# One order of the expert pages and units of four blocks in place of three epochs and doubles of two blocks

## The chip, the cores and the metric

The kernel runs on one core of a Trainium2 chip. The metric is the device time of one execution in microseconds (us). Engines are named as the profile names them: PE is TensorE (PEld its weight loads), DVE is VectorE, ACT is ScalarE, POOL is GpSimd and SP is SyncE. A q behind a name (SPq, ACTq) is the sequencer that issues register, semaphore and DMA instructions.

## The reference, cut to what matters

Two transformer layers over 2048 tokens of 256 values. The change touches only the last sublayer, a mixture of 160 experts of which each token uses 8:

```python
logits = x @ router_w.T + expert_bias[None, :]
probs = jax.nn.sigmoid(logits)
top_w, top_idx = jax.lax.top_k(probs, TOP_K)                      # 8 of 160
top_w = top_w / (jnp.sum(top_w, axis=-1, keepdims=True) + 1e-09)
top_w = top_w * ROUTED_SCALE
h1 = jax.nn.silu(jnp.einsum('th,eih->eti', x, w_gate))            # 256 -> 128
h1w = h1 * combine.T[:, :, None]
routed = jnp.einsum('eti,ehi->th', h1w, w_down)                   # 128 -> 256
shared = jax.nn.silu(x @ w_gate_shared.T) @ w_down_shared.T
return (routed + shared)
```

All is float32. The 2048 x 8 = 16384 pairs of token and expert are computed one by one and summed with their weights.

## The kernel before, in words

**Up to the experts.** The first layer and the attention parts of the second one take the first 1075 us; tiles of 128 tokens pass through them in order (16 tiles). As each tile is routed, its rows (256 values and the number of the pair, 272 words) are scattered by POOL into `xs_d` in HBM, which is divided in pages of 64 rows of one expert. A page is opened when an expert needs room. There is space for 416 pages, the most that any routing can need.

**The order of pages.** After the last tile `order_pages` sorts the pages and writes two tables in the first partition: `table[0]` with the expert whose weights each place needs (plus 1000 where the place's weights are there already, which makes the DMA's bounds check skip the transfer) and `table[1]` with the page. The sort key is the epoch and then the expert. There are three epochs: pages opened by the first 8 tiles, by the next 4 and by the last 4; their space is 9, 2 and 2 turns of 32 pages. In an epoch each of the 32 slots takes 9 (2, 2) consecutive pages of the sorted list, one each turn, so that a slot loads new weights only where the expert changes, and at the start of an epoch. Weights of one expert are 256 KB.

**The loop.** 416 pages are 208 blocks of two pages (128 rows) and 104 doubles of two blocks. `turn` transposes a double's rows on PE (4 instructions, L983) and DVE copies them (L987); `up` multiplies by the gate weights (16, L998), ACT applies Silu (L1003); `flip` transposes back (2, L1010), DVE copies (L1014); `down` multiplies by the down weights (8, L1023), DVE copies to `y` (L1029) and POOL scatters the rows to `y_d` in HBM in two indirect DMAs (L1033). In one step of the loop PE does down(m-4), flip(m-3), up(m-1), turn(m). DVE also computes the routing weights between (`weigh`, L1043).

**Who issues what.** SP issues, for each two doubles, one register load and 8 DMAs for weights (L894, L897), and one register load and 3 of the 8 DMAs for rows (L950, L953). It waits for down(m-7) before it loads the weights of double m. ACT issues the other 5 DMAs for rows, 6 doubles ahead, with a register load in each double. `xg` holds the rows of 16 doubles, `y` 6 results, the weights 8 doubles.

**The sum over experts.** From double 82 on, tiles 0 to 7 of `y_d` are read back (1 MB each, L1076) on SP's queue, and DVE adds their rows into `X` between the steps of the loop (three instructions in each double, L1094). Tiles 8 to 11 are read near the loop's end, tiles 12 to 15 when every row of `y_d` has landed (L1064). After the loop tiles 8, 9, 11, 12 and 14 are summed on DVE (L1180), tiles 10, 13 and half of 15 on PE by diagonal matrices (L1171), the other half of 15 on DVE (L1184 to L1190). Each tile is stored when it is done.

Of the kernel before, what the change touches and what calls it, by code (L numbers as in the profile page):

```python
# [8 lines left out]
I32 = mybir.dt.int32  # L9
U32 = mybir.dt.uint32  # L10
# [17 lines left out]
DEEP = SLOTS // 4  # L28
AT_ONCE = 2
# [5 lines left out]
EARLY = 2  # L35
EPOCH_KEYS = 256
EPOCHS = ((8, 9), (4, 2), (4, 2))
# [186 lines left out]
def phase2(nc, a, turns, keys_values, routes, rings, sem, bank, X, XN, ident, small, dchain, pool_waits, resident, kT, vv, qs, qb, bg2, sc):  # L224
# [5 lines left out]
    with ph:  # L230
# [52 lines left out]
        jump = sb("jump", [P, EXPERTS])  # L283
# [20 lines left out]
        link(dve.memset(jump[:, :], 1.0))  # L304
        dve.memset(jump[:, EXPERTS - 1:EXPERTS], float(EPOCH_KEYS + 1 - EXPERTS)).then_inc(s_set, 1)
# [13 lines left out]
        for e in (pe, dve, pool):  # L319
            e.wait_ge(s_set, 12)  # L320
# [411 lines left out]
        def count_pages(j):  # L732
            yield 273.00
            few, many = P * TOPK * j // PAGE, (P * TOPK * (j + 1) + EXPERTS * (PAGE - 1)) // PAGE
            ends_epoch = [sum(tiles for tiles, _ in EPOCHS[:n + 1]) - 1 for n in range(len(EPOCHS))]
            mark = ones_e if j == TILES - 1 else jump if j in ends_epoch else owner
            unsure = [c for c in range(CHUNKS) if P * (c + 1) > few and (P * c < many or j in ends_epoch)]
            for n, c in enumerate(unsure):
                last = dve.scalar_tensor_tensor(out=(late[:, :], spot[:, 0, :])[n % 2], in0=ends[j % 2][:, 1:], scalar=page[:, c:c + 1],
                                                in1=mark[:, :], op0=ALU.is_le, op1=ALU.mult, accum_out=counts[:, c, j:j + 1])  # L740
                if n % 2 and c < unsure[-1]:
                    link(last)
            R.done(j, "dve", last, "counted")
            R.wait(dve, "counted", j)

        def order_pages():
# [35 lines left out]
            grid = lambda v, at, turns: v[:, at * SLOTS:(at + turns) * SLOTS].rearrange("o (s t) -> o s t", s=SLOTS)  # L782
            by_turn = lambda v, at, turns: v[:, at * SLOTS:(at + turns) * SLOTS].rearrange("o (t s) -> o s t", s=SLOTS)
            dve.wait_ge(s_pages, 2)
            link(dve.tensor_copy(key, bank[7][0:1, 0:PAGES]))
            link(dve.tensor_scalar(owners, key, PAGE_BITS, EPOCH_KEYS - 1, ALU.logical_shift_right, ALU.bitwise_and))
            link(dve.tensor_tensor(same[:, 1:], owners[:, 1:], owners[:, 0:PAGES - 1], ALU.is_equal))
            at = 0
            for _, turns in EPOCHS:
                dve.tensor_copy(by_turn(table[0], at, turns)[:, :, 0:1], grid(owners, at, turns)[:, :, 0:1])  # L790
                dve.scalar_tensor_tensor(out=by_turn(table[0], at, turns)[:, :, 1:], in0=grid(same, at, turns)[:, :, 1:], scalar=1000.0,
                                         in1=grid(owners, at, turns)[:, :, 1:], op0=ALU.mult, op1=ALU.add)
                for half in range(2):
                    first, some = half * BLOCKS + at * SLOTS // 2, turns * SLOTS // 2
                    last = dve.tensor_scalar(table[1][:, first:first + some].rearrange("o (t d) -> o d t", t=turns),
                                             key[:, at * SLOTS:(at + turns) * SLOTS].rearrange("o (d h t) -> o d h t", h=2, t=turns)[:, :, half, :],
                                             (1 << PAGE_BITS) - 1, None, ALU.bitwise_and)
                at += turns
# [5 lines left out]
            load_weights(nc, a, table, range(EARLY), w, s_w)  # L804
# [86 lines left out]
def load_weights(nc, a, table, doubles, w, s_w):  # L891

    sp, first = nc.sync, 4 * doubles[0]
    _, which = nc.values_load_multi_w_load_instructions(table[0][0:1, first:first + 4 * len(doubles)], engines=[mybir.EngineType.SP])  # L894
    for m in doubles:
        for k in range(4):
            sp.dma_start(w[m % DEEP * 4 + k], a["wexp"][bass.ds(which[4 * m + k - first], 1)].rearrange("a p n -> (a p) n"),  # L897
                         bounds_check="skip_entire_dma").then_inc(s_w[m % DEEP], 16)


def experts(nc, a, sem, bank, ident, table, xs_d, y_d, X, XN, tops, rates, spots, wts, spare, rings, dchain, out):


    flat = lambda v: v.rearrange("p m n -> p (m n)")
    pe, dve, act, pool, sp = nc.tensor, nc.vector, nc.scalar, nc.gpsimd, nc.sync
    UP, FLIP, DOWN, AHEAD, WEIGHED = 1, 3, 4, 6, 9
    FETCHED, RESULTS, HELD = 16, 6, 4
    ex, pT, xw, slot_id, w, xgT, (hidden, h), s_rows, s_table, s_w = rings
    ph = ExitStack()
    with ph:  # L910
# [13 lines left out]
        whole, partial, half_k = (8, 9, 11, 12, 14), (10, 13, TILES - 1), TOPK // 2  # L924
        diagonals = [(t, k) for t in partial for k in range(half_k if t == TILES - 1 else TOPK)]
        room = flat(xw[1][:, :, :]), flat(xw[0][:, :, :])[:, 512 * 3:]
        diag = [buf[:, n * P:(n + 1) * P] for buf in room for n in range(buf.shape[1] // P)]
        by_rows = lambda v: v.rearrange("p (k n) -> p k n", k=TOPK)
        early = [XN[:, 0:8, :], XN[:, 8:16, :], by_rows(flat(spots[:, :, :])[:, 0:TOPK * DIM])]
        final = [by_rows(flat(pT[:, 4 * z:4 * z + 4, :])) for z in range(2)]  # L930
        final += [by_rows(xg[:, 4 * z:4 * z + 4, :, :].rearrange("p d g n -> p (d g n)")[:, 0:TOPK * DIM]) for z in range(4)]
        g = [early[t % 3] for t in range(10)] + final
        s_early, s_final, s_added = [sem(f"s_early_rows{z}") for z in range(3)], [sem(f"s_final_rows{z}") for z in range(2)], sem("s_added")

        held = {}

        def load(m):
            for n in range(m, m + AT_ONCE):
                D.wait(sp, "pe", n - DEEP)
            load_weights(nc, a, table, range(m, m + AT_ONCE), w, s_w)  # L940

        def room_for(queue, m):
            gone = m - FETCHED
            if gone >= 0:
                T.wait(queue, "pe", gone)
                queue.wait_ge(s_y[gone % RESULTS], (gone // RESULTS + 1) * 32)

        def numbers(engine, half, block, n):
            first = half * BLOCKS + block
            return nc.values_load_multi_w_load_instructions(table[1][0:1, first:first + n], engines=[engine])[1]  # L950

        def fetch(queue, m, g, half, page):
            queue.dma_start(xg[half * PAGE:(half + 1) * PAGE, m % FETCHED, g, :], pages[bass.ds(page, 1)].rearrange("a p n -> (a p) n"),  # L953
                            bounds_check="skip_entire_dma").then_inc(s_g[m % FETCHED], 16)

        def rows_sp(m):
            upper = numbers(mybir.EngineType.SP, 0, 2 * m, 3)
            room_for(sp, m)
            for g in range(2):
                fetch(sp, m, g, 0, upper[g])  # L960
            room_for(sp, m + 1)
            fetch(sp, m + 1, 0, 0, upper[2])

        def rows_act(m):
            if m % 2 == 0:
                held["lower"] = numbers(mybir.EngineType.Activation, 1, 2 * m, 4)
                room_for(act, m)
                for g in range(2):
                    fetch(act, m, g, 1, held["lower"][g])
            else:  # L970
                upper = numbers(mybir.EngineType.Activation, 0, 2 * m + 1, 1)
                room_for(act, m)
                for g in range(2):
                    fetch(act, m, g, 1, held["lower"][2 + g])
                fetch(act, m, 1, 0, upper[0])

        def turn(m):
            bk = bank[m % 2]
            pe.wait_ge(s_g[m % FETCHED], (m // FETCHED + 1) * 64)
            T.wait(pe, "dve", m - 2)  # L980
            for c in range(2):
                for g in range(2):
                    last = pe.transpose(bk[:, (2 * c + g) * P:(2 * c + g + 1) * P], xg[:, m % FETCHED, g, c * P:(c + 1) * P], ident[:, :])  # L983
            T.done("pe", last)
            T.wait(dve, "pe", m)
            U.wait(dve, "pe", m - HELD)
            T.done("dve", dve.tensor_copy(xgT[m % HELD], bk[:, :]))  # L987

        def up(m):
            bk = bank[2 + m % 2]  # L990
            pe.wait_ge(s_w[m % DEEP], (m // DEEP + 1) * 64)
            T.wait(pe, "dve", m)
            U.wait(pe, "act", m - 2)
            for g in range(2):
                for c in range(2):
                    for half in range(2):
                        at = (2 * c + g) * P + half * PAGE
                        last = pe.matmul(bk[half * PAGE:(half + 1) * PAGE, g * P:(g + 1) * P], xgT[m % HELD][:, at:at + PAGE],  # L998
                                         w[m % DEEP * 4 + 2 * g + half][:, c * P:(c + 1) * P], start=(c == 0), stop=(c == 1))
# [905 lines left out]
```

## Time and profile before

| | us |
|---|---|
| median of 3 runs | 1563.28 (1560.14 to 1570.36) |
| the profiled execution | 1560.65 |
| its span in the trace | 1559.2 |
| granted TensorE clock over the span | 0.945 |
| PE busy, DVE busy, ACT busy, POOL busy | 1339.2, 993.5, 573.7, 545.2 |

The span is the time between the first and the last instruction in the trace; the execution is 1.45 us longer. Busy shares are means over stages with different limits; the change lies in the last 485 us, and only that stage is read here.

### The profile page before, as it was taken

To read this page: it belongs to the slowest core of one execution; us is meant where nothing else is said; L and a number is where in the kernel's file an instruction comes from. 1 tells how busy PE (TensorE), PEld (TensorE's weight loads), DVE (VectorE), ACT (ScalarE), POOL (GpSimd) and SP (SyncE) were. 2 spreads that over 40 slices of the span, in tenths; PEclk is the share of its full clock that TensorE was granted. 3 is DMA by queue.
4 is the path that set the end of the run, shared out by engine and by line. 5 is a ranking of instruction groups with operands and counts; after the bars stand their busy time and mean duration, and the time that the engine had idled before them with its cause. 6 is when DMAs were issued, how large, how long until landed. Compare 5 with 4: busy or idle time off the path is not lost. (4 is left out here: it accounts for less than half of the span.)

```text
span 1559.2 us, 34391 instructions
## 1 busy us (share of the span) xinstructions
PE 1339.2 (86%) x11447; PEld 897.1 (58%) x11447; DVE 993.5 (64%) x2798; ACT 573.7 (37%) x1696; POOL 545.2 (35%) x721
## 2 busy tenths in 40 slices
PE   7999999999996998888888888866688877887885
PEld 4666666666664566566656566644454544554554
DVE  3765666666654477888877888755455555554677
ACT  3444544545432555555555555521000000001110
POOL 1101101111001134555554555553344444444443
PEclk9999999999996899999999999988999999989898
DMA  8523132231300001111111111125998887797646
GB/s 253 169 77 108 62 121 84 99 108 62 122 1 27 15 33 53 61 51 54 50 60 52 59 50 40 37 81 172 305 304 255 249 253 236 218 277 233 199 152 240
DMA packets 132799, 198.05 MB, mean 127 GB/s; under 512 B 24165, under 2 KB 91396, under 8 KB 130704
## 3 DMA queue, kind: packets, MB, share of 16 engines
q1 hardware_dynamic: 66672, 110.22, 22.9%
q10 hardware_dynamic: 49824, 50.96, 10.7%
q0 software_dynamic: 16128, 34.67, 6.3%
q8 instruction: 94, 1.54, 0.4%
q14 instruction: 81, 0.66, 0.1%
HBM read 184.59 MB, written 78.25 MB: 169 GB/s over the span
## 5 line engine op out<-in xcount | busy, mean ns | idle before, releaser
L1033 POOL DMA_INDIRECT y_d<-y,xg x208 | 204.9, 985 | 260.9 <-DVE y L1029 216.7
L1003 ACT ACTIVATE ex<-bank 128x256 f32<-128x256 f32 x104 | 39.9, 383 | 407.7 <-PE bank L998 182.9
L987 DVE COPY ex<-bank 128x512 f32<-128x512 f32 x104 | 71.8, 690 | 173.3 <-remote 101.3
L727 POOL DMA_INDIRECT xs_d<-xw,slot_id x128 | 133.1, 1040 | 35.6 <-issue 31.2
L426 ACT ACTIVATE ex<-bank,nmC 128x256 f32<-128x256 f32 x256 | 119.4, 488 | 8.6 <-DVE nmC L420 8.1
L439 PE MATMUL bank<-ident,ex 128*128 128x128 f32 x512 | 81.7, 284 | 27.6 <-DVE pTC L445 14.4
L439 PEld LDWEIGHTS bank<-ident,ex 128*128 128x128 f32 x512 | 58.0, 143 | 74.8 <-issue 32.7
L420 DVE TENSOR_REDUCE nmC<-bank 128x2 f32<-128x512 f32 x128 | 82.0, 684 | 8.8 <-PE bank L411 8.7
L1029 DVE COPY y<-bank 128x512 f32<-128x512 f32 x104 | 71.6, 688 | 22.3 <-PE bank L1023 9.9
L983 PE MATMUL bank<-ident,xg 128*128 128x128 f32 x416 | 77.3, 315 | 9.7 <-DMA xg<-xs_d 9.2
L1666 POOL COPY recxB<-recB 128x128 f32<-128x128 f32 x32 | 8.4, 291 | 177.1 <-DVE recB L1661 177.1
L1327 POOL TENSOR_TENSOR stB<-stB,small 128x1 f32<-128x1 f32 x32 | 20.2, 632 | 140.7 <-DVE stB L1324 140.7
L1464 ACT ACTIVATE sm<-sm,nm 128x256 f32<-128x256 f32 x128 | 63.5, 501 | 15.8 <-DVE nm L1456 15.8
L1356 PE MATMUL bank<-cT,wk0a 128*128 128x512 f32 x128 | 62.6, 613 | 7.3 <-DMA wk0b<-in_wk0b 7.3
L983 PEld LDWEIGHTS bank<-ident,xg 128*128 128x128 f32 x416 | 48.9, 153 | 29.5 <-issue 19.9
L219 ACT COPY vvC<-bank 128x512 f32<-128x512 f32 x32 | 17.2, 589 | 121.0 <-PE bank L214 121.0
L1380 PE MATMUL bank<-wv0a,cT 128*128 128x512 f32 x128 | 60.3, 593 | 0.1
L411 PE MATMUL bank<-kTC,qxC 32*128 32x256 f32 x512 | 51.1, 433 | 10.3 <-ACT ex L426 9.8
L479 PE MATMUL bank<-pTC,vvC 128*32 128x128 f32 x1024 | 44.4, 276 | 17.6 <-issue 17.6
L426 ACT ACTIVATION_READ_ACCUMULATOR ex<-bank,nmC 128x1 f32 x256 | 56.4, 220 | 0.0
L1010 PE MATMUL bank<-ident,ex 128*128 128x128 f32 x208 | 49.2, 321 | 4.0 <-ACT ex L1003 4.0
L489 DVE TENSOR_TENSOR bothC<-bank,recT 128x512 f32<-128x512 f32 x16 | 11.1, 692 | 64.7 <-PE bank L479 64.7
(382 smaller groups left out, 3431.6 us busy)
## 6 DMA issues: line engine op xcount, KB each, us to landing
xs_d<-zeros ACTq DMA_DIRECT2D x16, 1768.0 KB, 7.1
pTC<-in_wexp SPq DMA_DIRECT2D x104, 256.0 KB
xg<-xs_d ACTq DMA_DIRECT2D x260, 68.0 KB
cT<-in_ctx SPq DMA_DIRECT2D x32, 512.0 KB, 3.7
wh<-in_wexp SPq DMA_DIRECT2D x52, 256.0 KB
cT<-in_wexp SPq DMA_DIRECT2D x52, 256.0 KB
kTC<-in_wexp SPq DMA_DIRECT2D x52, 256.0 KB
vvC<-in_wexp SPq DMA_DIRECT2D x52, 256.0 KB
```

Of the source, the lines that this page charges most:

```text
L411: last = pe.matmul(bank[hp][:, 256 * b:256 * b + 256], qx[z][rows, m, b, :, :].rearrange("p h t -> p (h t)"), kT[z][rows, m, 256 * b:256 * ...
L420: D.done(i, "dve", dve.tensor_reduce(nm[:, u, :], bank[hp][:, :].rearrange("p (b n) -> p b n", b=2), AX.X, ALU.max, negate=True), f"m{u}")
L426: last = act.activation(ex[:, u, 256 * b:256 * b + 256], bank[hp][:, 256 * b:256 * b + 256], ACT.Exp, bias=nm[:, u, b:b + 1], accum_out=su ...
L439: last = pe.transpose(bk[:, q * P:(q + 1) * P], ex[:, u, q * P:(q + 1) * P], ident[:, :])
L727: pool.indirect_dma_start(out=xs_d, out_offset=bass.IndirectOffsetOnAxis(ap=slot_id[z][:, k:k + 1], axis=0), in_=xw[z][:, k, :], in_offset ...
L983: last = pe.transpose(bk[:, (2 * c + g) * P:(2 * c + g + 1) * P], xg[:, m % FETCHED, g, c * P:(c + 1) * P], ident[:, :])
L987: T.done("dve", dve.tensor_copy(xgT[m % HELD], bk[:, :]))
L1029: D.done("dve", dve.tensor_copy(y[:, n, :, :].rearrange("p g n -> p (g n)"), bk[:, :]))
L1033: pool.indirect_dma_start(out=y_d, out_offset=bass.IndirectOffsetOnAxis(ap=who, axis=0), in_=y[:, n, g, :], in_offset=None, bounds_check=l ...
L1356: pe.matmul(bank[m][:, :], wka[:, m * P:(m + 1) * P], cT[z][:, 0, :], start=True, stop=False)
L1380: pe.matmul(bank[q][:, :], cT[z][:, 0, q * P:(q + 1) * P], wva[:, :], start=True, stop=False)
L1464: last = act.activation(sm[:, j, n, :], sm[:, j, n, :], ACT.Exp, bias=nm[:, h:h + 1], scale=-1.0, accum_out=sums[:, h:h + 1])
```

## The change

It does eight things.

1. The three epochs go. All pages are sorted by expert alone, and each of the 32 slots takes 13 consecutive ones. `order_pages` writes both tables in one pass, in the order in which they are read.
2. The step of the loop is a unit of two doubles (four blocks, eight pages): PE does turn (two doubles), down (two) of unit m-2, flip (one of twice the width) of unit m-1, up (all four blocks) of unit m. Silu and the copy of flip are 512 wide.
3. SP issues for each unit 8 DMAs for weights and 2 for rows, ACT 6 for rows; each has one register load for all numbers of its kind. SP waits for the second down of unit m-4.
4. ACT issues the rows of unit m+4 after Silu of unit m; at the start those of units 0 and 1, then two units in each of the first two steps.
5. No tile is summed inside the loop. All 16 tiles are read when every row of `y_d` has landed, in a ring of 8 places. Ten are summed on DVE (pairs of tiles in turns), five and a half on PE.
6. 48 diagonals (before 20) are made by ACT after the last down, in the freed places of the weights.
7. `table[0]` moves to a part of `xw[0]`, so DVE waits for the stored rows of the even tiles before it writes the table.
8. Two memsets and the marks of the epochs' ends go from the setup and from `count_pages`.

```diff
-DEEP = SLOTS // 4
-AT_ONCE = 2
+DEEP = SLOTS // 8
-EARLY = 2
-EPOCH_KEYS = 256
-EPOCHS = ((8, 9), (4, 2), (4, 2))
+UNITS = DOUBLES // 2
+AT_SP = 2
...
+            dve.wait_ge(s_rows[0], 16 * TOPK * TILES // 2)
+            by_slot = lambda v: v.rearrange("o (u k t) -> o u k t", u=DEEP, k=8)
+            unit_major = lambda v: v.rearrange("o (t u k) -> o u k t", u=DEEP, k=8)
...
+            dve.tensor_copy(unit_major(table[0])[:, :, :, 0:1], own[:, :, :, 0:1])
+            dve.tensor_copy(unit_major(table[0])[:, :, :, 1:], old[:, :, :, 1:])
+            last = dve.tensor_scalar(unit_major(table[1]), at_rows, (1 << PAGE_BITS) - 1, None, ALU.bitwise_and)
...
-    UP, FLIP, DOWN, AHEAD, WEIGHED = 1, 3, 4, 6, 9
-    FETCHED, RESULTS, HELD = 16, 6, 4
+    FLIP, DOWN, AHEAD, WEIGHED = 1, 2, 4, 12
+    FETCHED, RESULTS, HELD = 16, 6, 2
...
+        def rows_sp(m):
+            page = load_numbers(nc, mybir.EngineType.SP, table[1], m, 4)
+            room_for(sp, m)
+            for k in range(AT_SP):
+                fetch(sp, m, k // 2, k % 2, page[k])
...
+        def load(m):
+            which = load_numbers(nc, mybir.EngineType.SP, table[0], m, 8)
+            D.wait(sp, "pe", 2 * (m - DEEP) + 1)
+            load_weights(nc, a, which, m, w, s_w)
...
+        def rows_act(m):
+            page = load_numbers(nc, mybir.EngineType.Activation, table[1], m, 8)
+            room_for(act, m)
+            for k in range(AT_SP, 8):
+                fetch(act, m, k // 2, k % 2, page[k])
...
+        for m in range(UNITS + DOWN):
+            if m < UNITS:
+                turn(m)
+            if DOWN <= m:
+                down(m - DOWN)
+            if FLIP <= m < UNITS + FLIP:
+                flip(m - FLIP)
+            if m < UNITS:
+                up(m)
+                for n in range(min(2 * m + 2, m + AHEAD), min(2 * m + 4, m + 1 + AHEAD, UNITS)):
+                    rows_act(n)
+                for b in range(4 * m, 4 * m + 4):
+                    weigh(b)
...
+        for queue in (sp, act):
+            for n in range(RESULTS):
+                queue.wait_ge(s_y[n], 32 * ((DOUBLES - n - 1) // RESULTS + 1))
+        for t in range(TILES):
...
+            queue = act if t < RING and t % 2 else sp
+            if t < TILES - 1:
+                queue.dma_start(g[t % RING], mine[t]).then_inc(s_row[t % RING], 16)
...
+        for n in range(len(diag)):
+            spread(n)
```

## Rows read from the trace of the kernel before

**Rows 1.** Windows of L1029 alone: window, length, DVE (one copy per double), clock, DMA, GB/s.
```profile
1102.00:1138.00 36.00, 5.52 (x8) 1.00 1.08 312
1138.00:1381.30 243.30, 40.67 (x59) 0.91 0.83 251
1381.30:1441.00 59.70, 8.93 (x13) 0.89 0.84 257
1441.00:1512.00 71.00, 10.96 (x16) 0.87 0.58 181
```

**Rows 2.** The chain of work that ended last, one step: start, us, what.
```profile
1206.47 2.00 issue
1208.47 1.09 PE bank L998 x16
1209.56 0.59 PE bank L983 x4
1210.15 1.02 PE bank L1023 x8
1211.17 0.37 PE bank L1010 x2
1211.54 1.02 PE bank L998 x16
```

**Rows 3.** Timeline around one stop of PE: start, us, instruction, idle before it.
```profile
1488.21 0.65 PE L983 MATMUL bank<-ident,xg 128*128 128x128 f32 x4
...
1491.89 0.69 DVE L987 COPY ex<-bank 128x512 f32<-128x512 f32 x1 [3.15 <-remote]
```

**Rows 4.** Timeline of SP's queue, one cycle and the start of the next.
```profile
1177.79 4.49 SPq L897 DMA_DIRECT2D pTC<-in_wexp  x8
1183.15 1.96 SPq L953 DMA_DIRECT2D xg<-xs_d  x3
1185.93 2.84 SPq L897 DMA_DIRECT2D wh<-in_wexp  x4
```

**Rows 5.** Waits of SP's queue from 1120 to 1500: total, times, longest.
```profile
SPq L894 <- PE bank L1023: 0.9, 2, 0.5
```

**Rows 6.** The chain at the end of the kernel.
```profile
1535.47 2.38 DMA y_d<-y,xg
1537.91 7.15 DMA xg<-y_d
```

**Rows 7.** DMA view, 1075 to 1503: SP's hardware queue (packets, MB, share).
```profile
q1 hardware_dynamic: 42048, 70.45, 54.2%
```

**Rows 8.** Timeline of PE when the last of the first weights arrive.
```profile
1120.20 0.32 PE L998 MATMUL bank<-vvC,ex 128*64 128x128 f32 x1 [1.10 <-DMA xw<-in_wexp]
```

**Rows 9.** Register loads and row DMAs by line: count, ns least/median/most.
```profile
L894 SPq TENSOR_LOAD <-bh x52: 3/530/859, 1075.0 to 1505.3; - x52
...
L950 ACTq TENSOR_LOAD <-tern x104: 284/305/516, 1080.4 to 1493.8; - x104
...
L953 ACTq DMA_DIRECT2D xg<-xs_d x260: 476/492/1466, 1081.1 to 1495.6; - x130
```

**Rows 10.** Groups of the page: POOL's scatters of the loop.
```profile
L1033 POOL DMA_INDIRECT y_d<-y,xg x208 | 204.9, 985 | 260.9 <-DVE y L1029 216.7
```

**Rows 11.** Windows of the end: PE, PEld, DVE, ACT, POOL, clock, DMA, GB/s.
```profile
1543.00:1545.00 2.00, 0.00 (x0) 0.00 (x0) 0.00 (x0) 0.00 (x0) 0.00 (x0) 0.50 1.03 434
...
1547.00:1549.00 2.00, 2.00 (x6) 1.55 (x6) 2.00 (x6) 0.00 (x0) 0.00 (x0) 0.50 0.95 240
```

**Rows 12.** Timeline of DVE: the sums after the loop.
```profile
1545.08 0.48 DVE L1180 SCALAR_TENSOR_TENSOR X<-xg,wts,X 128x256 f32<-128x256 f32 x1 [5.61 <-DMA xg<-y_d]
1545.48 0.48 DVE L1180 SCALAR_TENSOR_TENSOR X<-pTC,wts,X 128x256 f32<-128x256 f32 x1
```

**Rows 13.** Groups from 1536 to the end: PE's sums.
```profile
L1171 PE MATMUL bank<-xg,xw 128*128 128x256 f32 x24 | 8.6, 531 | 9.3 <-DMA xg<-y_d 9.3
```

**Rows 14.** L727, the scatters to `xs_d`, from 1050 to 1080.
```profile
L727 POOL DMA_INDIRECT xs_d<-xw,slot_id x11: 967/972/1079, 1051.6 to 1066.5; - x11
```

More of the change, by code:

```diff
@@ L888, in wait, with load_numbers, load_weights, experts @@
             eng.wait_ge(self.sem[e], b + 1)
[L891 to L904, printed above, removed]
+def load_numbers(nc, engine, words, m, n):
+    return nc.values_load_multi_w_load_instructions(words[0:1, 8 * m:8 * m + n], engines=[engine])[1]
+def load_weights(nc, a, which, m, w, s_w):
+    for k in range(8):
+        nc.sync.dma_start(w[m % DEEP * 8 + k], a["wexp"][bass.ds(which[k], 1)].rearrange("a p n -> (a p) n"),
+                          bounds_check="skip_entire_dma").then_inc(s_w[m % DEEP], 16)
+def experts(nc, a, sem, bank, ident, table, xs_d, y_d, X, tops, rates, spots, wts, spare, rings, dchain, out):
     pe, dve, act, pool, sp = nc.tensor, nc.vector, nc.scalar, nc.gpsimd, nc.sync
-    UP, FLIP, DOWN, AHEAD, WEIGHED = 1, 3, 4, 6, 9
-    FETCHED, RESULTS, HELD = 16, 6, 4
+    FLIP, DOWN, AHEAD, WEIGHED = 1, 2, 4, 12
+    FETCHED, RESULTS, HELD = 16, 6, 2
     ex, pT, xw, slot_id, w, xgT, (hidden, h), s_rows, s_table, s_w = rings
@@ L929, in experts @@
[L929 to L935, printed above, removed]
@@ L937, in load @@
-        def load(m):
[L938 to L962, printed above, removed]
@@ L977, in turn @@
-        def turn(m):
[L978 to L987, printed above, removed]
+        sums = "ddp" * 5 + "p"
@@ new lines, in experts, with room_for, fetch @@
+        diags = [t for t in range(TILES) if sums[t] == "p"]
+        diag = [buf[:, n * P:(n + 1) * P] for buf in spare for n in range(8)]
+        def room_for(queue, m):
+            for gone in range(2 * m - FETCHED, 2 * m + 2 - FETCHED):
+                if gone >= 0:
+                    queue.wait_ge(s_y[gone % RESULTS], (gone // RESULTS + 1) * 32)
+                    T.wait(queue, "pe", gone)
+        def fetch(queue, m, g, half, page):
+            queue.dma_start(xg[half * PAGE:(half + 1) * PAGE, (2 * m + g // 2) % FETCHED, g % 2, :], pages[bass.ds(page, 1)].rearrange("a p n -> (a p) n"),
+                            bounds_check="skip_entire_dma").then_inc(s_g[m % (FETCHED // 2)], 16)
@@ new lines, in turn @@
+        def turn(m):
+            pe.wait_ge(s_g[m % (FETCHED // 2)], (m // (FETCHED // 2) + 1) * 128)
+            for d in (2 * m, 2 * m + 1):
+                bk = bank[d % 2]
+                T.wait(pe, "dve", d - 2)
+                for c in range(2):
+                    for g in range(2):
+                        last = pe.transpose(bk[:, (2 * c + g) * P:(2 * c + g + 1) * P], xg[:, d % FETCHED, g, c * P:(c + 1) * P], ident[:, :])
+                T.done("pe", last)
+                T.wait(dve, "pe", d)
+                U.wait(dve, "pe", m - HELD)
+                T.done("dve", dve.tensor_copy(xgT[d % 4], bk[:, :]))
@@ L1002, in up @@
             V.wait(act, "pe", m - HELD)
-            U.done("act", act.activation(hidden[m % HELD], bk[:, 0:2 * P], ACT.Silu))
+            U.done("act", act.activation(hidden[m % HELD], bk[:, :], ACT.Silu))
         def flip(m):
@@ L1008, in flip @@
             V.wait(pe, "dve", m - 2)
-            for g in range(2):
+            for g in range(4):
                 last = pe.transpose(bk[:, g * P:(g + 1) * P], hidden[m % HELD][:, g * P:(g + 1) * P], ident[:, :])
@@ L1012, in flip @@
             V.wait(dve, "pe", m)
[L1013 to L1014 removed]
+            D.wait(dve, "pe", 2 * (m - HELD) + 1)
+            V.done("dve", dve.tensor_copy(h[m % HELD], bk[:, :]))
         def down(m):
[L1017 removed]
             V.wait(pe, "dve", m)
[L1019 to L1024 removed]
@@ L1147, in experts @@
-        D.wait(sp, "pe", DOUBLES - DEEP + 1)
-        for t in (10, 11):
-            read(sp, t)
-        for t in range(6):
-            sp.wait_ge(s_added, TOPK * (t + 1))
-            store(sp, t)
-        for queue in (sp, act):
-            landed(queue, DOUBLES)
-        read(sp, 12)
-        read(act, 13)
-        read(sp, 14)
-        read(act, TILES - 1, slice(0, half_k))
-        read(act, TILES - 1, slice(half_k, TOPK), s_late)
-        for t in range(6, EARLY_TILES):
-            sp.wait_ge(s_added, TOPK * (t + 1))
-            store(sp, t)
@@ L1849, in program @@
                kT, vv, *prepared[0:3], sc)
-        experts(nc, a, sem, bank, ident, table, xs_d, y_d, X, XN, tops, rates, spots, wts, spare, rings, dchain, out)
+        experts(nc, a, sem, bank, ident, table, xs_d, y_d, X, tops, rates, spots, wts, spare, rings, dchain, out)
 def lay_out(i):
```

247 lines of the change are left out of this document (91 added, 156 removed).

## The prediction

> **What bounds the kernel now.** PE is busy for 1339.2 of 1559.2 us, but that is a mean over stages, and the change lies behind 1075 us, so I read that stage: first progress by windows, then the chain, then the timelines of PE and SP, last the tail. L1029 runs once for each double and serves as the clock of the loop [rows 1]: 8 doubles in 36 us while DMA runs at 312 GB/s and a share above 1; then 59 in 243.3 us, 4.12 each or 8.25 for two; 13 in 59.7 us (9.2 for two), 16 in 71.0 us (8.9 for two). The chain shows why it is 8.25 [rows 2]: work of one double is 1.02 + 0.59 + 1.02 + 0.37 = 3.0 us (the next L998 starts 3.07 us after the one before), so two are 6.14, and once in two doubles PE stops for about 2.0 us in front of `up` (L998). What it waits for is DVE's copy of the turned rows. That copy began at 1491.89 although PE's transposes had been done at 1488.86, with releaser "remote" [rows 3]: PE's signals arrive 3.0 us late, in this row, and I take it for the stops of its kind. I don't know the cause. It stands on no engine's work.
>
> SP is nearly as slow. A cycle of 8 weights and 3 rows took 1177.79 to 1185.93, 8.14 us [rows 4], and SP waited for PE 0.9 us in all in 380 us [rows 5]: it is never idle, and is just fast enough. It bounds soon after PE.
>
> The tail begins when the last scatter has landed at 1537.9 and takes 21.3 us: 7.15 until the first late tiles are there, DVE's sums, a store [rows 6].
>
> **The change part by part.** *Weights.* The trace gives the count before: SP's queue moved 70.45 MB [rows 7], less 155 row pages of 69.6 KB (10.8) and 7 reads of `y_d` of 1.049 MB (7.3), leaves 52.3 MB, 200 weights of 0.262 MB. Counting the reference's routing by the kernel's rule gives 200 too, and for the new order 129: 329 pages of 111 experts are in use, 26 loads fill the slots (32 before) and about 2.1 a unit follow (4.5 before). 18.6 MB fewer. Empty pages gather in the last slots of each turn instead of the loop's end, so traffic is even.
>
> *Start.* PE waits for weights until up of double 7 at 1120.2 [rows 8]. Six loads fewer are 1.57 MB, 5 us at 312 GB/s [rows 1]. Against it ACT issues rows of units 2 and 3 only after the first Silu, a block of 12 DMAs of about 0.65 us (0.49 and its register work) [rows 9], 8 us; both are near the DMA's own pace. I take up of unit 3 at 1117, bounds 1113 and 1125.
>
> *The unit.* PE's work stays 6.14. Each of SP's cycles loses one row DMA, 1.96/3 = 0.65 us [rows 4], its register loads stay two (0.53 us for eight numbers) [rows 9]. From 8.25, the pace it keeps now, 7.6; fewer real weights may help, at most down to the 7.3 that 11 DMAs allow less one in a cycle of 8.0 us. The stop is partly hidden: between turn and up there now stand two downs and a wide flip, 2.04 + 0.5 to 0.7 = 2.6 us, where before there were 1.02 + 0.37 = 1.4. Signal 3.0 late, two copies of 0.69 behind it, less 2.6, leaves 1.8 us; where the delay falls on Silu or flip, whose slack is 3.3, it leaves 0.7. That makes 6.8 to 7.9. I take 7.5 for both together. ACT has 6 x 0.65 + 0.3 = 4.2 us of issue after each Silu, hidden in the unit; it saves one register load of 0.3 us in two doubles [rows 9], worth nothing. POOL needs 4 x 1.28 = 5.1 us (0.985 each, and about 0.3 from one to the next) [rows 10], hidden too. DVE loses the adds.
>
> *End of the loop.* 48 units x 7.5 = 360: the last up starts at 1477 and ends at 1479. Then Silu, down, copy, and eight scatters of 1.28 from about 1.8 us on, 12 us, and 2.4 to land [rows 6]: 1493.5, against 1537.9. Gain 44.4 us. The diagonals of ACT (48 x 0.39 = 19 us) lie beside the reads of the first tiles.
>
> *Tail.* 16 tiles of 1.049 MB are 16.8 MB, all behind the landing. Undisturbed the late reads ran at 434 GB/s, beside stores and sums at 240 [rows 11]. 2.1 MB of stores go out beside them. At 370 GB/s the reads take 45 us, ends 39 and 60. DVE does an add every 0.395 us [rows 12], 6.3 us for the two tiles in three that are its own, while three tiles arrive in 8.5; PE needs 9 x 0.36 = 3.2 us for its tile (8.6 us for 24), most of them at the lower of its two clock levels, 1.2 GHz, granted 0.50 [rows 11, 13]. So DMA bounds, and behind the last half tile come four chained adds, the join and the store, 4.4 us. With 1.2 to start: 51 us, against 21.3. Loss 29.7 us.
>
> The Trainium skill, "DMA: Bandwidth & Descriptors", section Bandwidth, gives 425 GB/s for a 16 MB load with one core of the pair at work and some 358 where HBM is shared; the trace agrees with the first in the stretch before the sums (434), and no run here shows a whole 16 MB. By 425 the sum would be 5 us lower than mine, by 358 1.5 us higher.
>
> *The rest.* The table now waits for the even tiles' rows. Three of the last even tile and eight of the odd one were issued from 1051.6 to 1067.5 [rows 14], and weights are first loaded at 1075.0 from that table [rows 9]: nothing, and if they were late, as much as they are late. Setup and `count_pages` lose few short DVE instructions in a stage that PE bounds: nothing.
>
> *Sum.* 1560.65 - 44.4 + 29.7 = 1546, and with rounding 1547. The profiled run lies 2.6 us under the median, and I don't correct for it.
>
> **The rivals.** *A, the stop keeps its whole price, slower.* If the late signals are a delay in each unit that the new order doesn't hide (six row DMAs in one block on ACT, two copies on DVE behind one late signal, a long wide up behind both), the unit takes 8.25 as now or up to 8.5. Then 1117 + 48 x 8.25 = 1513, landing at 1529.5, end at 1580.5 and 1582 with the 1.45 outside the span; at 8.5 1594. For it: the stop is as long in the stretch where no weights are loaded (the row of rows 3 is from there), so fewer loads don't cure it. Against: the slack really doubles. It decides from a unit of 7.8 us on: there the gain of the loop is eaten by the tail.
>
> *B, the stops go.* If they come from the crowded DMA queues (share 0.83) or from the two reads of registers on ACT, the unit falls to 6.4 to 7.0: 1117 + 48 x 6.7 = 1439, and 1508 in the end. For it: where the chain shows no stop a double takes 3.07 us [rows 2]. Against: the share was 0.58 from 1441 to 1512 and the pace no better [rows 1]; and SP's own cycle would then bound at 7.3 or more.
>
> *C, the tail is longer than its bytes.* The reads hold the rate of their worst stretch, 240 GB/s: 70 us for them, 25 more than taken, 1572. The ring of 8 places helps it: read 8 can't start before tile 0 is summed, and each later one waits in the same way.
>
> **How the numbers follow.** Within 1% is 1548 to 1579 against the median 1563.28, about what a measurement here can tell from no change. My forecast (unit of 7.2 to 7.8, 1532 to 1561) has 0.44 and lies on both sides of 1548. A has 0.32, most of it above 1579. B has 0.14, C 0.10. Faster: half of the forecast's 0.44 and B, 0.37. Same: the other half, a part of A and C, 0.31. Slower: 0.32. The range 1516 to 1589 takes in the forecast with the ends of start and tail, most of A, all of C and the slower half of B. Likeliest alone: 1532 to 1561.
>
> **What would show it.** Right: about 52 steps of 7.5 us between pairs of the copies of down, 129 weights moved, one stop per unit of 1 to 2 us in front of up or flip, all rows of `y_d` landed near 1494, reads of 45 us at 370 GB/s, PE's and DVE's sums waiting for DMA. Wrong: if a unit takes over 7.8 us, if the first units wait for rows that ACT issued late, or if the tail falls under 300 GB/s.

## The result and the profile after

The changed kernel takes 1590.08 us (median of 10 runs, 1583.08 to 1593.25), the kernel before beside it 1562.04 (10 runs): ratio 1.018, 95% interval 1.015 to 1.021. It is slower, by 1.5 to 2.1%, where 1547 was forecast. The profiled execution has a span of 1591.9 us. Three of its largest groups on the page (line, engine, operation | busy us, mean ns | idle us before them and its main releaser):

```profile
L1002 POOL DMA_INDIRECT y_d<-y,xg x208 | 205.7, 989 | 259.0 <-DVE y L998 210.6
...
L971 ACT ACTIVATE ex<-bank 128x512 f32<-128x512 f32 x52 | 31.1, 597 | 416.0 <-remote 242.5
...
L978 PE MATMUL bank<-ident,ex 128*128 128x128 f32 x208 | 36.5, 301 | 56.0 <-ACT ex L971 54.8
```

PE now stops in front of flip (L978), for Silu (L971), and Silu waits for a releaser called "remote", as DVE's copy did in [rows 3]. Silu runs once in a unit and is the clock of the loop; its window (length, ACT, clock, DMA share, GB/s) holds 39 units:

```profile
1173.50:1499.40 325.90, 23.29 (x39) 0.91 0.60 177
```

325.9 / 39 = 8.36 us a unit, against 8.25 for two doubles before [rows 1]. Now one unit in the timelines of POOL, ACT, DVE and PE (start, us, what, idle before it). Its `up` (L966) began at 1158.43 and was issued in 1.97 us:

```profile
1159.20 0.97 POOL L1002 DMA_INDIRECT y_d<-y,xg  x1 [3.47 <-DVE y L998]
1160.48 1.09 POOL L1002 DMA_INDIRECT y_d<-y,xg  x1 [0.30 <-issue]
1161.87 0.97 POOL L1002 DMA_INDIRECT y_d<-y,xg  x1 [0.30 <-issue]
1163.15 0.98 POOL L1002 DMA_INDIRECT y_d<-y,xg  x1 [0.30 <-issue]
1167.55 0.97 POOL L1002 DMA_INDIRECT y_d<-y,xg  x1 [3.42 <-DVE y L998]
...
1165.27 0.60 ACT L971 ACTIVATE ex<-bank 128x512 f32<-128x512 f32 x1 [7.75 <-DMA y_d<-y,xg]
...
1165.38 1.29 DVE L955 COPY ex<-bank 128x512 f32<-128x512 f32 x2 [3.92 <-issue]
1166.59 1.28 DVE L998 COPY y<-bank 128x512 f32<-128x512 f32 x2
...
1165.92 0.66 PE L978 MATMUL bank<-ident,ex 128*128 128x128 f32 x4 [1.74 <-ACT ex L971]
1166.77 1.12 PE L966 MATMUL bank<-pTC,ex 128*64 128x128 f32 x8 [0.20 <-issue]
```

What to see: Silu starts 6.84 us after up began, though up took 1.97, and DVE's copies of turn start 0.11 later. The signals of up, turn and down, given one after the other over 4 us by PE's rows, arrive together. (The trace models the ends of matmuls, so it can't tell a late signal from a matmul that ends late; I say "late signals" for both.) They do so 1.14 us after the last of four scatters has ended (1163.15 + 0.98 = 1164.13). From there it is 0.11 + 1.21 + 0.68 + 0.28 us through DVE to the next scatter at 1167.55. So the unit is a ring: 4.93 us for four scatters, 1.14 to the release, 2.28 to the next scatter, 8.35 in all. Silu, flip and the next up hang on the same release. It is so throughout: all 40 Silus at the ends of these 39 units start 1.00 to 1.58 us after the end of a fourth scatter, and the means of the parts, 4.88 + 1.20 + 2.27, are the 8.36 of the window.

The clock is lower in this window than in some below (0.91, and 1.00 there), but it doesn't set the unit: the up at 1158.43 ran at a granted clock of 1.00 in 1.97 us, the next at 1166.77 at 0.54 in 3.54 us, and their two units, from Silu to Silu, took 8.35 and 8.25 us.

The kernel before shows it too, once one looks at POOL around the stop of [rows 3]. Two rows of its timeline, the first and the last of the four scatters ahead of that stop, with a gap of 0.55 us in their middle:

```profile
1485.69 0.97 POOL L1033 DMA_INDIRECT y_d<-y,xg  x1 [1.07 <-DVE y L1029]
...
1489.96 0.97 POOL L1033 DMA_INDIRECT y_d<-y,xg  x1 [0.30 <-issue]
```

The last ends at 1490.93, and DVE's late copy starts 0.96 later, at 1491.89. It is less regular here. From 1130 to 1500 that copy stands for over 1.5 us 41 times: 34 of these stops end 0.5 to 1.7 us after the end of a scatter, often of the second of two, and seven end while a scatter is being issued or just as it ends. A signal isn't always held to the end of a train.

The start of the loop, in the timelines of ACT and PE: after the first Silu ACT issues 12 DMAs for rows, 9.6 us, the second Silu waits behind them, and turn of unit 2 stands until its rows are there:

```profile
1100.95 9.61 ACTq L924 DMA_DIRECT2D xg<-xs_d  x12
1110.61 0.60 ACT L971 ACTIVATE ex<-bank 128x512 f32<-128x512 f32 x1 [9.77 <-issue]
...
1112.85 1.97 PE L951 MATMUL bank<-ident,xg 128*128 128x128 f32 x8 [6.48 <-DMA xg<-xs_d]
```

The end, in the chain and in windows (length, PE, PEld, DVE, ACT, POOL, clock, DMA share, GB/s):

```profile
1538.19 2.04 DMA y_d<-y,xg
...
1541.67 22.31 DMA pTC<-y_d
```
```profile
1540.20:1550.00 9.80, 1.22 (x2) 0.50 (x2) 1.91 (x5) 7.52 (x26) 0.00 (x0) 0.50 0.87 349
1550.00:1580.00 30.00, 20.02 (x68) 16.18 (x69) 24.18 (x61) 7.73 (x26) 0.00 (x0) 0.79 1.02 421
1580.00:1591.90 11.90, 6.95 (x31) 5.45 (x30) 8.26 (x20) 0.75 (x2) 0.00 (x0) 1.00 0.69 240
```

The last rows land at 1540.2 and the end is 51.7 us later; before it was 21.3 [rows 6]. The reads run at 421 GB/s while DVE and PE both sum. The Trainium skill, "DMA: Bandwidth & Descriptors", section Bandwidth, has 425 GB/s for a load of 16 MB; this trace agrees, with stores beside the reads.

### The profile page after: what moved, and what is told of

It is laid out like the page before. It is cut to its first block and busy times, and to the rows that moved or that the text cites. A ratio compares the mean times of both kernels' runs of the same rounds, so it can differ in the third digit from the quotient of the medians.

```text
span 1591.9 us, 33973 instructions
## 1 busy us (share of the span) xinstructions
PE 1351.2 (85%) x11501; PEld 941.6 (59%) x11501; DVE 967.9 (61%) x2708; ACT 575.1 (36%) x1675; POOL 546.5 (34%) x721
## 5 line engine op out<-in xcount | busy, mean ns | idle before, releaser
L1002 POOL DMA_INDIRECT y_d<-y,xg x208 | 205.7, 989 | 259.0 <-DVE y L998 210.6
L955 DVE COPY ex<-bank 128x512 f32<-128x512 f32 x104 | 67.5, 687 | 231.0 <-issue 122.8
L971 ACT ACTIVATE ex<-bank 128x512 f32<-128x512 f32 x52 | 31.1, 597 | 416.0 <-remote 242.5
L434 PE MATMUL bank<-ident,ex 128*128 128x128 f32 x512 | 82.2, 285 | 27.2 <-DVE pTC L440 13.4
L434 PEld LDWEIGHTS bank<-ident,ex 128*128 128x128 f32 x512 | 58.3, 144 | 74.7 <-issue 30.8
L978 PE MATMUL bank<-ident,ex 128*128 128x128 f32 x208 | 36.5, 301 | 56.0 <-ACT ex L971 54.8
L951 PE MATMUL bank<-ident,xg 128*128 128x128 f32 x416 | 61.8, 296 | 19.5 <-DMA xg<-xs_d 19.5
L998 DVE COPY y<-bank 128x512 f32<-128x512 f32 x104 | 66.8, 682 | 7.3 <-PE bank L992 3.6
L978 PEld LDWEIGHTS bank<-ident,ex 128*128 128x128 f32 x208 | 23.1, 146 | 80.0 <-ACT ex L971 77.5
```

The costliest lines, as they stand in the source:

```text
L434: last = pe.transpose(bk[:, q * P:(q + 1) * P], ex[:, u, q * P:(q + 1) * P], ident[:, :])
L955: T.done("dve", dve.tensor_copy(xgT[d % 4], bk[:, :]))
L998: D.done("dve", dve.tensor_copy(y[:, n, :, :].rearrange("p g n -> p (g n)"), bk[:, :]))
L1002: pool.indirect_dma_start(out=y_d, out_offset=bass.IndirectOffsetOnAxis(ap=who, axis=0), in_=y[:, n, g, :], in_offset=None, bounds_check=l ...
```

## The experiments

Each time stands against the kernel before on the same chip, whose median moved between 1549.34 and 1563.70 from chip to chip. A period is the time for four blocks (a unit, or two doubles), from windows like the one above with 39 of them. "Up to Silu" is the mean from the first matmul of up to the start of its Silu.

**What sets 8.35 us.** Five kernels, one run each, and a sixth for the kernel before.

`no_scatter`, with its waits taken out as well:

```diff
-                D.wait(pool, "dve", d)
-                for g in range(2):
-                    who = xg[:, d % FETCHED, g, DIM:DIM + 1].bitcast(U32)
-                    pool.indirect_dma_start(out=y_d, ...).then_inc(s_y[n], 16)
```

> The changed kernel without POOL's 208 scatters of the expert loop and the waits for them; the sums at the end read rows of xs_d in their place, so the routed part of the output is left out. In the changed kernel a unit takes 8.35 us: from the first matmul of up to Silu 6.85 us, although the last matmul of up ends after 2.0 to 3.5, then Silu 0.60, flip 0.66 and 0.2 of signals. Theory P (PE's signals are held up while POOL's scatters are being issued; they come 1.1 to 1.3 us after the end of the fourth one): up to Silu falls to 2.0 to 3.5 us and the unit to 6.1 to 6.8; the last down is over some 85 to 110 us earlier. Theory S (SP's issue of DMAs, which shows no waits in the changed kernel, sets 8.3): the unit stays at 8.2 to 8.4, and the time falls only by the 9 to 12 us of the last scatters and their landing. Theory W (PE's true work is 8.2 us and the rows show dispatch): the same, 8.2 to 8.4.

1444.41 us against 1549.34. Window of its Silu (L970):

```profile
1143.90:1353.90 210.00, 23.33 (x39) 1.00 0.78 215
```

5.38 us a unit, and up to Silu 2.01 in most of them, 2.83 at most from the fifth on. Theory P holds; S and W fall. SP issues the same ten DMAs in a unit, so its cycle of 8.3 us was no bound of its own. The chain stands on PE alone in this window: PE's records had told its true work, and it bounds here.

`no_weights`, with the counts of its waits for weights adapted:

```diff
         for m in range(1, UNITS):
-            load(m)
+            if m < DEEP:
+                load(m)
```

> The changed kernel with the weights of the first four units alone: SP issues no weights from the fifth unit on (384 issues and 103 real loads fewer), and later experts are computed with wrong weights. Theory S: SP's cycle falls from 8.3 to 2.3 us, PE's signals are no longer held up by the issue of weights, and the unit falls to 6.1 to 7. Theory P: up to Silu stays at 6.85 us and the unit at 8.3. Theory W: 8.3 too.

1569.84 against 1549.34; 311.3 / 39 = 7.98 us a unit, up to Silu 5.4:

```profile
1165.40:1476.70 311.30, 23.29 (x39) 0.92 0.39 110
```

The unit is nearly P's answer, but up to Silu isn't (5.4 for the 6.85 that P expected). The trace shows why: the signals come earlier. In 21 of 40 units Silu starts while a scatter is still being issued, as here in the fourth one, where in the changed kernel none does:

```profile
1228.36 0.97 POOL L1002 DMA_INDIRECT y_d<-y,xg  x1 [0.30 <-issue]
...
1228.88 0.60 ACT L971 ACTIVATE ex<-bank 128x512 f32<-128x512 f32 x1 [8.59 <-remote]
```

So SP's issues have a part in how long the signals are held, though the scatters have by far the larger one in the time. How the two act together is open; 0.37 us a unit go with the weights.

`narrow_scatter` writes `y[:, n, g, 0:64]` into a `y_d` of 64 columns; `none_lands` has `last_pair = pool.to_reg(0)`:

> The changed kernel with 208 scatters as before, but of 64 of the 256 values of each row (256 bytes for 1024), into a narrower y_d; the sums at the end read rows of xs_d. Theory P (issue): the number of scatters decides, and the unit stays at 8.2 to 8.4. Rival B (bytes): it falls to 6 to 7 us.

> The changed kernel with all of its 208 scatters issued, but with a bound of 0 on the pair's number, so that only the row of pair 0 is written and every other one is left out by the bounds check; the sums at the end read rows of xs_d. If what holds PE's signals up is the issue on POOL, up to Silu stays at 6.8 us and the unit at 8.2 to 8.4. If it is the rows' way to HBM, the unit falls to 5.4 to 6.2 and the time to 1445 to 1490.

1595.04 against 1552.33 and 1590.06 against 1553.48; 8.33 and 8.34 us a unit. In `none_lands`, where no row but one is on its way, the last scatter and the Silu that it holds up are:

```profile
1217.08 0.97 POOL L1002 DMA_INDIRECT y_d<-y,xg  x1 [0.31 <-issue]
...
1219.18 0.60 ACT L971 ACTIVATE ex<-bank 128x512 f32<-128x512 f32 x1 [7.65 <-DMA y_d<-y,xg]
```

1.13 us from the end of the one to the other, as before. It is the issue on POOL, neither the bytes (256 a row for 1024) nor their landing.

`half_scatters` (`for g in range(1)` and the counts of the waits halved):

> The changed kernel with one scatter per double in place of two (104 of 208), so that half of the pairs are never written; the sums at the end read rows of xs_d. The ring as a sum: from the release of PE's signals 2.3 us through DVE to the first scatter, 2.25 for two scatters, 1.1 to the release: 5.7 us a unit, time 1445 to 1470. If the hold-up were a fixed delay of some 3 us in each unit whatever the number of scatters, the unit would stay at 8.2 to 8.4.

1468.38 against 1553.48:

```profile
1140.00:1373.50 233.50, 23.30 (x39) 0.99 0.76 219
```

5.99 us a unit, and a fixed delay is ruled out. 0, 2 and 4 scatters: 5.38, 5.99, 8.36 us. The ring's sum gave 5.7, but this doesn't test it to 0.3 us: most units take 5.4 to 6.3, single ones up to 9.05, PE's own pace is 5.38, and 53% of the chain in this window lies on SP's queue.

`before_no_scatter`, the same removal in the kernel before:

> The kernel before without POOL's 208 scatters of the expert loop and the waits for them; its sums read rows of xs_d, so the routed part of the output is left out. If the scatters are the cause of its stop in front of up as well, two doubles take PE's 6.0 to 6.3 us in place of 8.25, and the time is 1425 to 1455. If SP's cycle of 8.14 us is a bound of its own, they take 8.0 to 8.2, and the time is 1530 to 1550.

1473.08 against 1563.70; its Silu is L1002, 78 doubles:

```profile
1143.80:1415.20 271.40, 29.91 (x78) 0.97 0.91 244
```

Two doubles take 6.96 us for 8.46 in the same stretch of before (330.0 / 39). 1.50 us of the period were this too, and SP's cycle was no bound at 8.14. The period lies 0.7 above what I expected. The chain in this window tells what is next: 44% of it lies on SP's queue (L897, L952, L949, L894), 11% on weights on their way and 22% on PE, and SP waits for PE 2.6 us in 271. So SP's 11 DMAs for two doubles do become the bound, in the main, at about 7 us. No run with fewer of them tests that.

**Can the late signals be hidden by order?**

`order_apart` changes the step, `before_ahead` the distances in the kernel before:

```diff
+        turn(0)
         for m in range(UNITS + DOWN):
-            if m < UNITS:
-                turn(m)
-            if DOWN <= m:
-                down(m - DOWN)
+            if m + 1 < UNITS:
+                turn(m + 1)
+            if m < UNITS:
+                up(m)
             if FLIP <= m < UNITS + FLIP:
                 flip(m - FLIP)
-            if m < UNITS:
-                up(m)
+            if DOWN <= m:
+                down(m - DOWN)
```
```diff
-    UP, FLIP, DOWN, AHEAD, WEIGHED = 1, 3, 4, 6, 9
+    UP, FLIP, DOWN, AHEAD, WEIGHED = 2, 4, 5, 6, 9
```

> The changed kernel with PE's step in the order turn(m+1), up(m), flip(m-1), down(m-2), so that between up and its flip, and between turn and its up, there lies 5 us of PE's work or more where there was 3.1. Theory L (late signals are a latency, and PE's capacity is the 6.1 us that its rows show): the unit falls from 8.35 to 6.3 to 7.3, the time by 50 to 100 us. Theory S (SP's issue sets the pace): 8.2 to 8.4, and the time within 1%. Theory W: the same as S.

> The kernel before with turn two doubles ahead of up, flip four and down five (each one more). Theory L: the stop of 2 us in front of up goes, two doubles take 6.3 to 7.3 us where they take 8.25, and the time falls by 45 to 90 us. Theory S: SP's cycle of 8.14 us bounds soon, two doubles take 8.1 to 8.3 and the time stays within 1%. Theory W: no change.

Ratios 1.0275 (1.0239 to 1.0311) and 1.0103 (1.0056 to 1.0149); periods 8.48 and 8.77. Theory L's answer came in neither: more of PE's work between signal and use gained nothing, as a ring through the scatters would have it. `before_ahead` is the cleaner of the two. `order_apart` also came to wait for rows, which its turn needs a unit earlier while SP still issues them one ahead, some 1.5 us a unit in the window of its period (a row of its waits from 1100 on: total, times, longest):

```profile
PE bank L951 <- DMA xg<-xs_d: 77.2, 39, 7.3
```

`down_first`:

```diff
-            if m < UNITS:
-                turn(m)
             if DOWN <= m:
                 down(m - DOWN)
+            if m < UNITS:
+                turn(m)
```

> The changed kernel with down(m-2) ahead of turn(m) in PE's step, and so DVE's copies of down ahead of those of turn. All of the computation is done. Theory P as a sum: the 2.3 us from the release of the signals to the next scatter fall by DVE's two copies of turn to 1.0, and the unit from 8.35 to 6.9 to 7.4; the time falls by 45 to 75 us below the changed kernel, to 1505 to 1540. Rival S (SP's issue of DMAs is a bound of its own near 8.3): no change, 1575 to 1600. Rival F (PE's own order bounds: turn now stands right ahead of up, whose rows must be copied first, as the kernel before has it): 8.0 to 9.

1541.92 against 1552.33, ratio 0.9936 (0.9902 to 0.9970), some 2.4% or 38 us below the changed kernel (0.9936 against 1.018), where 45 to 75 were expected. Its unit, 290.3 / 39 = 7.44 us, is just above what the ring gave, and the time 2 us above. Its fourth scatter, the Silu behind it and the next scatter:

```profile
1205.61 1.00 POOL L1002 DMA_INDIRECT y_d<-y,xg  x1 [0.30 <-issue]
1209.56 0.97 POOL L1002 DMA_INDIRECT y_d<-y,xg  x1 [2.95 <-DVE y L998]
...
1208.14 0.60 ACT L971 ACTIVATE ex<-bank 128x512 f32<-128x512 f32 x1 [7.16 <-DMA y_d<-y,xg]
```

From release to scatter it is now 1.42 us (2.28 in the changed kernel), but the release comes 1.53 behind the scatter's end (1.14). The means over its window are 4.83 + 1.40 + 1.22 = 7.45 us: the ring's sum holds here too, with a later release than I took. The start gained as well. The fifth up begins at 1120.15, not at 1133.64; 8.6 us of that are a loop that began earlier behind the same code (first up at 1087.88, not 1096.52), and 4.9 remain for the swap.

`after_ring` and `before_ring`, built for the ring. The first; the second does the same with two doubles in the kernel before:

```diff
-            load(m)
-            if m + 1 < UNITS:
-                rows_sp(m + 1)
+            load(m)
+            if m + 2 < UNITS:
+                rows_sp(m + 2)
...
+            if DOWN <= m:
+                down(m - DOWN)
+            if FLIP <= m < UNITS + FLIP:
+                flip(m - FLIP)
+            if m + 1 < UNITS:
+                turn(m + 1)
+            if m < UNITS:
+                up(m)
```

> The changed kernel with the step down(m-2), flip(m-1), turn(m+1), up(m), and SP's rows issued two units ahead of the weights in place of one. All of the computation is done. By the ring the copies of down come first after the release, flip's signal passes ahead of the second scatter, and up no longer waits for the copy of a turn of its own step: 1.0 us to the first scatter, 4.8 for four, 1.1 to the release, 6.9 a unit, where down first alone gave 7.44; the time is 1505 to 1525. Rival (the hold-up falls on another of PE's signals, as in the order with turn one unit ahead, which had 8.5): 7.4 to 8.5, 1540 to 1600.

> The kernel before, epochs and early sums as they are, with PE's work in steps of two doubles: down(m-4), down(m-3), flip(m-2), flip(m-1), turn(m+2), turn(m+3), up(m), up(m+1), and SP's rows four doubles ahead. All of the computation is done. By the ring two doubles take 6.9 to 7.3 us in place of 8.25, and the time falls by 50 to 70 us to 1480 to 1505. Rival S (SP's cycle of 8.14 us with 11 DMAs bounds): 8.1 to 8.3, 1540 to 1560. Rival (the hold-up moves to another signal): 8.3 and more.

Ratios 1.0010 (0.9977 to 1.0042) and 1.0142 (1.0091 to 1.0193), periods 7.53 and 8.95: no shorter ring. The timeline of PE in `after_ring` shows a second thing that the sum lacked:

```profile
1207.42 0.60 PE L992 MATMUL bank<-wh,ex 128*64 128x256 f32 x4
1208.80 0.38 PE L992 MATMUL bank<-wh,ex 128*64 128x256 f32 x1 [0.78 <-issue]
1209.53 0.38 PE L992 MATMUL bank<-wh,ex 128*64 128x256 f32 x1 [0.35 <-issue]
1210.26 0.42 PE L992 MATMUL bank<-wh,ex 128*64 128x256 f32 x1 [0.35 <-issue]
```

Its fourth scatter ran from 1208.25 to 1209.22. PE waits for no operand, yet begins one matmul every 0.73 us. Not only signals are held: PE that has run ahead is slowed as well. I take that for a reason why an order that gives it more to do in that time gains nothing; it isn't shown.

**Pauses between scatters.** A memset on POOL, waited for, ahead of each scatter, 128x256 (0.33 us) in `spaced`, `down_first_spaced` and `before_spaced`, 128x8 (0.12) in the two `short` ones; or one of 128x1024 (0.98) ahead of each pair in the two `pairs`:

```diff
+                    pool.memset(fill[:, :], 0.0).then_inc(s_fill, 1)
+                    pool.wait_ge(s_fill, 2 * d + g + 1)
```

> The changed kernel with a small memset on POOL ahead of each scatter, waited for, which sets them 1.7 to 1.9 us apart in place of 1.28. All of the computation is done. Theory P as a sum: four of them take 6.5 to 7.2 us in place of 4.8, and the unit becomes 10 to 11 us, the time 1660 to 1710. Rival G (PE's signals are held up only by scatters that follow each other without a gap): up to Silu falls to 2 to 3.5 us, the unit to 7 to 7.6, the time to 1520 to 1550.

> Both edits at once: down(m-2) ahead of turn(m), and the memset of 128x256 on POOL ahead of each scatter (alone the two gave 1541.9 and one look of 1555.9). Theory G (PE's signals are held up while scatters follow each other at 1.28 us without a gap, little when they stand 1.57 apart): the unit falls from 7.5 to POOL's own 4 x 1.57 = 6.3 or a little above, up to 6.9, and the time to 1485 to 1515. Rival (the two edits take away the same stop, or POOL's longer work costs what it gives): 7.2 to 7.7 us, 1530 to 1560.

> The same with a memset of 128x8, which takes POOL some 0.1 us less or more than that away: scatters about 1.35 to 1.45 apart. Theory G with the gap as what counts: the hold-up is between none (1.57) and full (1.28), and POOL's own bound is lower, 5.6 us; a unit of 6.0 to 7.4, and the time between that of the wider memset and 1542. If any instruction between two scatters is enough, the unit is 5.7 to 6.3 and the time 1470 to 1495.

> The kernel before with the memset of 128x256 on POOL ahead of each scatter. Its two doubles take 8.25 us, of which 2 are the stop in front of up. Theory G: the stop goes, two doubles take 6.4 to 7.2 us, the time falls by 50 to 90 us to 1460 to 1500. Rival S (SP's cycle of 8.14 us with 11 DMAs bounds next): 8.1 to 8.2, within 1% of before.

> The kernel before with a memset of 128x8 ahead of each scatter. As for the wider memset: theory G gives 6 to 7.6 us for two doubles, 1450 to 1530; rival S no change.

> The kernel before with a memset of 128x1024 on POOL (some 1.0 us), waited for, ahead of each double's pair of scatters. All of the computation is done. If signals pass in every pause of over 1.1 us, four scatters take 2 x (2.25 + 1.3) = 7.1 us and two doubles 7.1 to 7.4, and the time falls by 40 to 60 us to 1495 to 1515. If the pause only adds to the ring: 8.25 and more, up to 9.5, 1560 to 1620.

> The changed kernel with down(m-2) ahead of turn(m), and the same memset ahead of each double's pair of scatters. All of the computation is done. By the pauses 7.1 to 7.3 us a unit in place of 7.45, 1525 to 1535; if the pause only adds to the ring of DVE, scatters and release, 8.4 to 9.4, 1590 to 1640.

| kernel | us, median | ratio to before (95%) | period, us |
|---|---|---|---|
| spaced | 1555.88 (one run) | before 1552.33 | 7.57 |
| down_first_spaced | 1549.20 | 0.9967 (0.9944 to 0.9990) | 7.64 |
| down_first_short | 1545.82 | 0.9934 (0.9906 to 0.9961) | 7.58 |
| before_spaced | 1535.68 | 0.9887 (0.9848 to 0.9926) | 7.91 |
| before_short | 1561.27 | 1.0035 (1.0003 to 1.0067) | 8.38 |
| before_pairs | 1550.42 | 0.9921 (0.9886 to 0.9957) | 8.22 |
| down_first_pairs | 1534.84 | 0.9809 (0.9743 to 0.9874) | 7.17 |

More work for POOL made `spaced` faster than the changed kernel (in its one run), `before_spaced` and `before_pairs` faster than before and `down_first_pairs` faster than `down_first`; the other three gained nothing. No rule of mine gave the sizes. "Only without a gap" (G) expected 6.3 to 6.9 us from both edits together and got 7.64: with scatters 1.57 us apart PE's signals are still held, though less often (8 of 40 Silus start while a scatter is being issued, 15 of 40 in `spaced`). `down_first_pairs` came out as forecast for its unit, and there POOL is the bound (its timeline, two pairs):

```profile
1202.12 0.97 POOL L1005 DMA_INDIRECT y_d<-y,xg  x1 [0.28 <-POOL fill L1001]
1203.40 0.97 POOL L1005 DMA_INDIRECT y_d<-y,xg  x1 [0.31 <-issue]
1204.36 0.98 POOL L1001 MEMSET fill<- 128x1024 f32 x1
1205.62 1.09 POOL L1005 DMA_INDIRECT y_d<-y,xg  x1 [0.28 <-POOL fill L1001]
```

3.5 us from pair to pair, 7.0 for two, and from 1160 to 1439 POOL waited for DVE 5.8 us in all. The same edit in the kernel before gave 8.22 and not 7.1 to 7.4; POOL waited for DVE 44.7 us in that stretch, so it isn't the bound there, and why is open. `down_first_pairs` beats the kernel before by 1.9% and, by the ratios, the changed one by 3.6%; `before_spaced` beats them by 1.1% and 2.9%. A shorter memset ahead of the pairs wasn't tried.

## Why the prediction was wrong

**Its sum, term by term.** Up of unit 3 came at 1126.11, not 1117: 9.1 late, and 1.1 outside my bounds. Of that 4.6 lie ahead of the loop: SP issued the first weights at 1080.50, and at 1075.91 in the profiled execution of before. Over the traces of all kernels here that time lies between 1065.5 and 1080.5, so how much of it the change costs (the table's new wait and place, which I put at nothing) is open. The other 4.5 fit the block of 12 issues on ACT, which took 9.6 us and not 8, with turn of unit 2 waiting behind it. The 48 units to the last up (1521.97) took 395.9, not 360: 35.9. From there to the landing at 1540.2 it was 18.3 and not 16.5: 1.8. The tail took 51.7 and not 51: 0.7. Together 47.4, and 1546 + 47.4 is the profiled 1593.3.

**The step that failed** is the one on the unit: "POOL needs 4 x 1.28 = 5.1 us, hidden too". Its size was right (4.93 from the first start to the last end), its place wrong. In the changed kernel the scatters lie on the ring that sets the period; taken out, the unit fell by 2.98 us, from 8.36 to 5.38. In the kernel before they cost 1.50 us in two doubles, by the same late signals, but no sum of mine gives its period. I had the delay of 3.0 us in hand [rows 3] and wrote that it "stands on no engine's work", after looking at PE, DVE, ACT and SP alone. From an unknown cause I then made a latency that more work of PE could hide (slack of 2.6 for 1.4). None of `order_apart`, `before_ahead` and `before_ring`, which give more such work, gained anything.

**SP as next bound.** I took 0.65 us off the unit for one DMA less in SP's cycle. SP's cycle followed the unit (8.3) and fell to 5.38 in `no_scatter`: its 8.14 us [rows 4] were as much held up as PE's signals. That it hardly waited [rows 5] didn't make it a bound; the same ten issues fit into 5.38. That it would bound soon after PE was right for the kernel before, but at some 7 us for 11 issues (`before_no_scatter`), not at 8.14.

**Rival A** named the right side, place of the wait ("two copies on DVE behind one late signal") and size (8.25 to 8.5, 1582 to 1594), with 0.32, and its point that fewer loads don't cure the stop was borne out. But it had no cause, so nothing could raise its chance. **Rival B** (crowded queues or register reads, 6.4 to 7.0) fell for the causes that it gave; the stops did go, to 5.38, when the scatters did. **Rival C** fell: 421 GB/s, no 240.

**What was right.** The loss of 30 us in the tail (measured 51.7 - 21.3 = 30.4), with DMA as its bound and the diagonals beside the reads; that its 51.7 came so near to my 51 is partly luck, as the last read landed 43.4 us behind the last scatter, not 46.2, and the work behind it took 8.3 us, not 4.4. (At 425 GB/s in place of 370 the reads' 16.8 MB take 5.9 us less, not the 5 that I gave.) The weights: SP's queue moved 41.07 MB from 1074 to 1530, less 104 pages of rows (7.2) 33.8, 129 loads. They bought nothing that shows, as the loop didn't wait for them. The landing came 2.3 us later than before (1540.2 for 1537.9). From the first issue of weights to the landing it was 459.7 us for 462.0, so the loop paid for 2.3 of the tail's 30.4, and the late beginning took 4.6: 32.7 more in the span.

## What to carry to other kernels

When a wait has the releaser "remote" and stands on no engine's work, lay the timelines of all engines side by side around three such waits, those off the path too; here the end of POOL's last scatter stood 1.0 to 1.6 us ahead of each of 40 Silus of the changed kernel. Before slack is counted against a delay, ask whether the delayed signal feeds the work that delays it: then it is a ring, its parts add up, and only fewer parts or another order of those behind the release shorten it. Two steps swapped in the changed kernel gave back all that the change had lost and 0.6% more.

## What the runs showed of the hardware

While POOL issues a train of four indirect scatters (0.97 us each, 1.28 apart), PE's signals are held up. In the changed kernel they come together 1.0 to 1.6 us after the last scatter's end, and the unit is the same (8.33 and 8.34 us for 8.36) with 256 bytes a row for 1024 and with all rows but one left out by the bounds check. The hold isn't always to the end of the train: signals came within it in the kernel before, with pauses between the scatters, and in 21 of 40 units when SP issued no weights. SP's issues stall in the same time, and its register instructions too: one MOVE between them takes up to 0.93 us in the changed kernel and 0.03 in `no_scatter`. In the changed kernel, around a Silu released at 1207.16 (the train ended at 1205.62), five took from 1202.47 to 1207.53 and the next three 0.59 (SP's timeline: start, us from the first to the last, count):

```profile
1202.47 0.01 SPq L887 DMA_DIRECT2D wf<-in_wexp  x1
1204.14 3.39 SPq L887 DMA_DIRECT2D cT<-in_wexp  x4
1207.71 0.59 SPq L887 DMA_DIRECT2D kTC<-in_wexp  x3
```

PE that has run ahead begins one matmul in 0.73 us (`after_ring`). The signals of DVE and ACT weren't late in these windows. What PE, SP and POOL share there, no run here tells; nor why the stage before the experts, with trains of up to five scatters to `xs_d` (1010.89 to 1017.31), shows no wait with the releaser "remote" from 600 to 1050 us. Whether the recording of the trace has a part in it, no run here tells either.
